# The mixing stage's normalised image turned whole in fp32, with its high and low parts split after the turn, and the value weight held in three tiles

## The chip, the cores and the metric

The kernel runs on one core of one Trainium2 chip. The metric is the device time of one execution in microseconds (us), taken as the median of the runs; lower is better. Engines are named as in the profile: PE is TensorE (matmuls, with PEld for its weight loads), DVE is VectorE, ACT is ScalarE, POOL is GpSimd, and SP issues most DMAs.

## The reference

A small vision tower runs on 32 images of 128 tokens and 192 channels: a mixing block, an expert block, a second attention and a feed-forward block. Only the mixing block is touched. For each image it computes, in the reference's terms:

```
h  = depthwise conv over the tokens, then h @ pw_w.T + pw_b, layer norm, relu
xn = layernorm(h) * ln_w                                     # 128 x 192
S  = softmax over t of causal (xn*W_qk[i]) (xn*W_qk[i]).T / sqrt(192)     # 12 heads
out = concat_i( S_i @ (xn - mean(wte)) / (row + 1) ) @ W_o.T        # 12*192 -> 192
h  = h + out
```

The kernel takes `W_o` into the values first: `g = xn @ W_o'`, 128 x 2304 with 192 columns for each head, and then adds twelve products `probs_t[i].T @ g[i]` up in one PSUM bank. The constant part, `mean(wte)`, comes off at the end for all images at once ("fix"). The product for `g` needs nearly fp32 precision and is done in fp32r with each operand as high part plus low part: high x high, low x high and high x low.

## The kernel before, in words

The mixing stage (`mixing_phase`) is one block in which each engine has its own program, written out by hand; semaphores are the only order between engines, and each engine runs its own list strictly in turn. A step `k` treats several images at once: scores and value products of image k, the weights' transposes and attend of image k-1, the normalised transposes of image k+1, and the pointwise product of image k+2.

PE in a step (`step` in the tensor program) does the scores (L614, L617), the twelve transposes of the weights (L626), the pointwise product (L583, L584), the transposes of the normalised image (L595, L603), the value products (L637, L638) and attend (L643). A product of fp32 operands shows as two instructions in the profile, one of fp32r operands and a transpose as one.

Three PSUM banks, `ring[0]` to `ring[2]`, carry both the transposed weights and the value products. Their turns are counted by `bank_free[i]`, which ACT raises after it has copied a bank out (`take_probs_t` L510, `take_g` L524), and DVE for `ring[0]` after the copy into `xs` (L359). The value products come in five column groups, four of 512 and one of 256, in the banks `G_BANK = (1, 2, 0, 1, 2)`: banks 1 and 2 are used twice, so the fourth group waits for ACT's `take_g` of the first and the fifth for that of the second. The second use of a bank is behind the product of the third group:

```
for j in range(5):
    wait_bank(b, used[b] + (1 if j >= 3 else 0))
    for i in range(4): ...   # L637
    ...                      # L638
```

ACT in a step copies the three banks of transposed weights, computes the exponentials of head group 0 (L516), copies the transposed image out of `o_ps` (`take_xt`, L504), computes group 1, copies value groups 0 and 1 (L524), computes group 2, and copies value groups 2 to 4 with the relu of image k+2 ahead of the fourth. At the step's end it writes the high part of the next normalised image (`high_part`, L498, L499).

DVE in a step adds image k-2's result to `h`, runs three convolution pieces (L315), each followed by the row maxima of one head group (L371), copies `xs` (L359), does the two layer norms of image k+2 with the scaling of image k+1 (`scale_0`, L363) between them, inverts the row sums, and writes the low part of the normalised image (`low_part`, L351, L353). POOL does the square roots (L254, L258), half of the scaling (L262), the normalising of the weights (L268) and two accumulating DMAs of the embedding table per step (L250).

The normalised image is split before it is turned. `xn` holds, side by side, high part, low part, and the last 64 channels of each twice; three fp32r transposes give the three stationary tiles `xs` of the value products, and four fp32r products with the identity give the sum of both parts, `xt`, for the scores. The value weight `w5` has five tiles, built at the start from three raw loads by ACT (L566), DVE (L444) and POOL (L294).

At the end, DVE sums `w5` over the heads (`sum_heads`, L452, four tiles) and the embedding table; PE multiplies the mean with these sums (L703 to L706), and DVE and POOL add the fix to all images.

Of the kernel before, what the change touches and what calls it, by code (L numbers as in the profile page):

```python
# [57 lines left out]
def mixing_phase(nc, io, keep):  # L58
# [3 lines left out]
    with ExitStack() as ctx:  # L62
# [16 lines left out]
        w5 = sb("w5", [L, 5, GW], F32R)  # L79
# [18 lines left out]
        xn = [sb(f"xn{q}", [L, 2 * D + 2 * L], F32R) for q in range(2)]  # L98
        xs = [sb(f"xs{q}", [L, 3, L], F32R) for q in range(2)]
# [14 lines left out]
        wo_sum = sb("wo_sum", [L, 4, D])  # L114
# [132 lines left out]
        def _(pool):  # L247
# [56 lines left out]
        def _(dve):  # L304
# [186 lines left out]
        def _(act):  # L491
# [85 lines left out]
        def _(pe):  # L577
# [1201 lines left out]
```

## Time and profile before

| | |
|---|---|
| median of 3 runs | 1089.76 us (1089.47 to 1090.37) |
| profiled execution, its time | 1092.5 us |
| its span, first to last instruction | 1090.7 us |
| PE busy | 1003.3 us, 92% of the span |
| DVE, ACT, POOL busy | 847.3, 596.9, 358.8 us |

The span is what the trace covers; the execution's own time is a little longer. A busy share is an average over four stages with different limits, and the mixing stage is the first and longest. In a timeline each line gives the start, the time to the end of the last of the merged instructions, the engine, the source line and the operation, with the idle time ahead of it and what ended that idle time in brackets where there was any. Starts of PE instructions follow each other more closely than their durations, since they are pipelined; the spacing of starts is what one costs.

### The profile page before, as it was taken

The numbers are of one execution on the slowest core, as the hardware profiler recorded it, in microseconds if no ns is written. First come the engines' busy times: TensorE is split into PE (matmuls) and PEld (weight loads), VectorE is DVE, ScalarE is ACT, GpSimd is POOL, SyncE is SP. The second block draws the span as 40 slices with busy tenths as digits, with TensorE's granted clock in tenths as the row PEclk, the third lists the DMA queues.
The fourth block names the chain that finished last, engine by engine and source line by source line (L and its number), as shares of the span: only waits on it lengthen the run. The fifth ranks groups of instructions, "written<-read, shape, count | busy, mean of one in ns | idle before, by whom it ended". The sixth has DMA issues, their size and how long they took to land. (4 is left out here: it accounts for less than half of the span.)

```text
span 1090.7 us, 21455 instructions
## 1 busy us (share of the span) xinstructions
PE 1003.3 (92%) x7940; PEld 844.7 (77%) x7940; DVE 847.3 (78%) x2313; ACT 596.9 (55%) x1794; POOL 358.8 (33%) x280
## 2 busy tenths in 40 slices
PE   1499999999999999999995899997899999879998
PEld 1368778777777777787774789997788888779998
DVE  7688888888888888887788876683677777478884
ACT  1456556556556466465452556553555666455654
POOL 2364464565555554444324212211111111011110
PEclk9699999999999999999997899998899999989999
DMA  7965546446446454000001800000100000000000
GB/s 174 221 121 113 97 78 117 90 85 116 83 92 116 74 101 87 1 1 1 1 1 10 239 2 1 2 5 18 52 2 3 2 3 2 2 8 23 29 31 29
DMA packets 25298, 60.92 MB, mean 56 GB/s; under 512 B 3446, under 2 KB 16363, under 8 KB 24812
## 3 DMA queue, kind: packets, MB, share of 16 engines
q0 software_dynamic: 7056, 38.54, 18.5%
q1 hardware_dynamic: 18140, 21.02, 7.9%
q8 instruction: 64, 1.05, 0.4%
q14 instruction: 38, 0.31, 0.1%
HBM read 56.11 MB, written 3.15 MB: 54 GB/s over the span
## 5 line engine op out<-in xcount | busy, mean ns | idle before, releaser
L637 PE MATMUL ring<-w,xs 128*128 128x512 f32 (+1 forms) x640 | 165.9, 381 | 1.0 <-DVE xs L359 0.6
L516 ACT ACTIVATE probs<-s_ps,nmax 128x128 f32<-128x128 f32 x384 | 140.9, 430 | 7.9 <-DVE nmax L371 7.9
L637 PEld LDWEIGHTS ring<-w,xs 128*128 128x128 f32 x640 | 113.0, 191 | 29.2 <-DVE xs L359 7.2
L643 PE MATMUL o_ps<-g,probs_t 128*128 128x192 f32 x768 | 132.8, 330 | 0.9 <-ACT probs_t L510 0.9
L510 ACT ACTIVATE probs_t<-ring 128x512 f32<-128x512 f32 x96 | 50.6, 598 | 147.2 <-PE ring L626 147.2
L643 PEld LDWEIGHTS o_ps<-g,probs_t 128*128 128x128 f32 x768 | 126.8, 193 | 1.3 <-issue 1.3
L1193 PE MATMUL hid_ps_f<-xs_f,w 128*128 128x256 f32 x768 | 121.5, 290 | 6.2 <-DVE xs_f L948 6.2
L1112 ACT ACTIVATE gf_f<-hid_ps_f,b 128x256 f32<-128x256 f32 x192 | 79.7, 466 | 82.3 <-PE hid_ps_f L1195 81.9
L1193 PEld LDWEIGHTS hid_ps_f<-xs_f,w 128*128 128x128 f32 x768 | 108.0, 195 | 6.8 <-issue 3.8
L254 POOL TENSOR_TENSOR rstd<-mv,nhalf 128x1 f32<-128x1 f32 x32 | 55.4, 1732 | 172.6 <-DVE mv L324 172.6
L268 POOL TENSOR_TENSOR probs<-probs,rinv 128x1536 f32<-128x1536 f32 x32 | 88.1, 2753 | 52.2 <-DVE rinv L379 52.2
L516 ACT ACTIVATION_READ_ACCUMULATOR probs<-s_ps,nmax 128x1 f32 x384 | 103.7, 270 | 0.0
L371 DVE CUSTOM_DVE_ANT_0 s_ps<-s_ps,mask 128x128 f32<-128x128 f32 x384 | 98.6, 316 | 5.4 <-PE s_ps L617 5.4
L888 POOL TENSOR_TENSOR rstd_f<-mv_f,nhalf 128x2 f32<-128x2 f32 x32 | 29.3, 915 | 221.1 <-DVE mv_f L931 221.1
L954 DVE TENSOR_TENSOR gl_f<-gf_f,gh_f 128x512 fp32r<-128x512 f32 x96 | 70.6, 746 | 33.6 <-ACT gh_f L1117 31.6
L614 PE MATMUL s_ps<-ys,xt 128*128 128x512 f32 x192 | 89.6, 604 | 3.6 <-POOL ys_half L262 2.7
L1504 ACT ACTIVATE probs_t_a<-bank_a 128x384 f32<-128x384 f32 x128 | 55.6, 489 | 62.5 <-PE bank_a L1565 62.4
L351 DVE SCALAR_TENSOR_TENSOR xn<-hc,rstd,xn 128x192 fp32r<-128x192 f32 x32 | 79.9, 2497 | 12.3 <-ACT xn L499 12.3
L524 ACT ACTIVATE g<-ring 128x512 f32<-128x512 f32 (+1 forms) x160 | 87.9, 617 | 0.5 <-PE ring L638 0.5
L1430 DVE TENSOR_REDUCE nmax_a<-bank_a 128x3 f32<-128x384 f32 x128 | 62.4, 551 | 20.5 <-PE bank_a L1550 20.5
L315 DVE SCALAR_TENSOR_TENSOR conv<-x_pad,taps,conv 96x512 f32<-96x512 f32 (+1 forms) x108 | 73.6, 698 | 4.7 <-ACT conv L531 4.7
L1207 PE MATMUL out_ps_f<-w,gh_f 128*128 128x384 f32 x384 | 72.8, 337 | 3.0 <-DVE h L963 3.0
(190 smaller groups left out, 2156.2 us busy)
## 6 DMA issues: line engine op xcount, KB each, us to landing
wte_acc<-in_wte POOLq DMA_DIRECT2D x49, 768.0 KB, 9.7
cls_a<-in_a SPq DMA_DIRECT2D x10, 576.0 KB, 10.1
out<-h SPq DMA_DIRECT2D x16, 192.0 KB, 2.0
x_pad<-in_x SPq DMA_DIRECT2D x2, 1152.0 KB, 31.1
raw<-in_ffn_w SPq DMA_DIRECT2D x4, 384.0 KB, 7.3
g<-in_w_o SPq DMA_DIRECT2D x1, 1152.0 KB, 9.9
g<-in_w_o SPq DMA_DIRECT2D x2, 576.0 KB, 14.4
probs<-in_w_o SPq DMA_DIRECT2D x1, 1152.0 KB, 21.7
```

The costliest lines, as they stand in the source:

```text
L268: nc.gpsimd.tensor_tensor(probs[:, q], probs[:, q], rinv[:, q, :, None].to_broadcast([L, H, L]), ALU.mult).then_inc(probs_ready, 1)
L315: nc.vector.scalar_tensor_tensor(dst, x_pad[:, c, first:last, t:t + L], taps[:, c, t:t + 1], dst, ALU.mult, ALU.add).then_inc(conv_step, 1)
L351: nc.vector.scalar_tensor_tensor(xn[q][:, D:2 * D], hc[:, q], rstd2[:, q:q + 1], f32(xn[q][:, 0:D]), ALU.mult, ALU.subtract).then_inc(xn_l ...
L371: ins = nc.vector.tensor_tensor_reduce(head, head, mask[:], 1.0, 3e38, ALU.add, ALU.min, nmax[:, q, HG * j + i:HG * j + i + 1])
L516: ins = nc.scalar.activation(probs[:, q, i, :], s_ps[:, j, L * (i % HG):L * (i % HG) + L], ACT.Exp, bias=nmax[:, q, i:i + 1], scale=-1.0, ...
L524: nc.scalar.activation(g[q][:, lo:hi], ring[G_BANK[j]][:, 0:hi - lo], ACT.Copy).then_inc(bank_free[G_BANK[j]], 1)
L614: nc.tensor.matmul(s_ps[:, j, :], xt[q][:, 0, :], ys[:, HG * j:HG * j + HG, :].rearrange("p h l -> p (h l)"), start=True, stop=False)
L637: nc.tensor.matmul(ring[b][:, 0:hi - lo], stack[i], w5[:, i, lo:hi], start=(i == 0), stop=False)
L643: ins = nc.tensor.matmul(o_ps[:, 0:D], probs_t[:, j, :], g[q][:, D * j:D * j + D], start=(j == 0), stop=(j == H - 1))
L1112: ins = nc.scalar.activation(gf[:, c, :], hid_ps[i][:, T2 * (c % 2):T2 * (c % 2) + T2], ACT.Gelu, bias=b1[:, c:c + 1])
L1193: nc.tensor.matmul(bank[:, at:at + T2], w1[:, s, cols], xs[q][:, s % 3, :], start=(s == 0), stop=False)
L1207: nc.tensor.matmul(out_ps[:, i, 0:2 * D], gh[q][:, c, t], w2[:, c].rearrange("f s d -> f (s d)"), start=(c == 0), stop=False, skip_group_c ...
```

## The change: what it does

The normalised image stays in fp32 and is turned by two fp32 transposes into `o_ps`: channels 0 to 127, and channels 128 to 191 twice, one below the other. The split into high and low part is made after the turn: ACT copies `o_ps` twice, into `xt` (fp32, for the scores) and into `xs_hi` (fp32r), and DVE subtracts `xs_hi` from `o_ps` into `xs_lo`. The transposes into `ring[0]` and the copy into `xs` are gone. Attend, which writes `o_ps` again, now waits for `xs_lo` and no longer for `xt`.

The value weight has three tiles: high and low part of channels 0 to 127, and `ENDS`, which holds the last 64 channels' high part in one half of its rows and low part in the other, exchanged at column 1280 (`ODD`). The low part of the image times the high part of the weight's last channels then needs 64 rows, the lower for some column groups and the upper for others. `open_bank` runs that product first in each bank; groups 0 and 1, and groups 2 and 3, are opened together, and `fill_bank` adds the four 128-row products. The five column groups and their banks are in the same order of banks, with other columns. Building the weight needs three loads, two conversions on ACT and three subtracts on DVE; POOL's part is gone, as are one sum over heads and one fix product.

```diff
-w5 = sb("w5", [L, 5, GW], F32R)
+w3 = sb("w3", [L, 3, GW], F32R)
...
-xn = [sb(f"xn{q}", [L, 2 * D + 2 * L], F32R) for q in range(2)]
-xs = [sb(f"xs{q}", [L, 3, L], F32R) for q in range(2)]
+xn = [sb(f"xn{q}", [L, 2 * L]) for q in range(2)]
+xs_hi = [sb(f"xs_hi{q}", [L, 2, L], F32R) for q in range(2)]
+xs_lo = [sb(f"xs_lo{q}", [L, 2, L], F32R) for q in range(2)]
...
-WO_ROWS = ([(0, 128, 0)], [(128, 192, 0), (0, 64, 64)], [(64, 192, 0)])
-raw = [g[0][:, :], g[1][:, :], probs[:].rearrange("p a h l -> p (a h l)")[:, 0:GW]]
+WO_ROWS = ([(0, 128, 0)], [(128, 192, 0), (128, 192, 64)])
+WO_LOADS = 3
+raw = [g[0][:, :], g[1][:, :]]
...
-G_COLS = [(j * BANK, min((j + 1) * BANK, GW)) for j in range(5)]
+ODD = 2 * BANK + 256
+G_COLS = ((0, BANK), (ODD, ODD + BANK), (BANK, 2 * BANK), (ODD + BANK, GW), (2 * BANK, ODD))
+HI, LO, ENDS = 0, 1, 2
...
-    pool.wait_ge(w_hi, 2)
-    nc.gpsimd.tensor_tensor(w5[0:64, 4, :], raw[1][0:64], f32(w5[0:64, 1, :]), ALU.subtract).then_inc(w_lo, 1)
...
     def low_part(k, q):
-        dve.wait_ge(xn_hi, 2 * k + 2)
-        nc.vector.scalar_tensor_tensor(xn[q][:, D:2 * D], hc[:, q], rstd2[:, q:q + 1], f32(xn[q][:, 0:D]),
-                                       ALU.mult, ALU.subtract).then_inc(xn_lo, 1)
-        nc.vector.scalar_tensor_tensor(twice(xn[q], 1), hc[:, q, None, L:D].to_broadcast([L, 2, 64]),
-                                       rstd2[:, q:q + 1], f32(twice(xn[q], 0)), ALU.mult,
-                                       ALU.subtract).then_inc(xn_lo, 1)
-    def take_xs(k, q):
-        dve.wait_ge(xs_in_bank, k + 1)
-        nc.vector.tensor_copy(xs[q][:].rearrange("p a b -> p (a b)"), ring[0][:, 0:3 * L]).then_inc(bank_free[0], 1)
+        dve.wait_ge(xs_hi_ready, k + 1)
+        nc.vector.tensor_tensor(xs_lo[q][:].rearrange("p c l -> p (c l)"), o_ps[:, 0:2 * L],
+                                f32(xs_hi[q][:]).rearrange("p c l -> p (c l)"), ALU.subtract).then_inc(xs_lo_ready, 1)
...
-        if k == 0:
-            low_part(1, 1)
...
-            take_xs(k + 1, 1 - q)
+            low_part(k + 1, 1 - q)
...
-        if ahead2:
-            low_part(k + 2, q)
...
-    nc.vector.memset(f32(w5[64:128, 4, :]), 0.0).then_inc(w_pad, 1)
...
-    convolve(1, 7, 9)
+    convolve(1, 7, TAP_STEPS)
+    dve.wait_ge(wqk_sq, 2)
+    scale_0(0, 0)
     low_part(0, 0)
-    convolve(1, 9, TAP_STEPS)
-    dve.wait_ge(wqk_sq, 2)
-    take_xs(0, 0)
-    scale_0(0, 0)
...
-    dve.wait_ge(w_in, 16 * 4)
+    dve.wait_ge(w_in, 16 * WO_LOADS)
     dve.wait_ge(w_hi, 1)
-    nc.vector.tensor_tensor(w5[:, 3, :], raw[0], f32(w5[:, 0, :]), ALU.subtract).then_inc(w_lo, 1)
+    nc.vector.tensor_tensor(w3[:, LO, :], raw[0], f32(w3[:, HI, :]), ALU.subtract).then_inc(w_lo, 1)
+    dve.wait_ge(w_hi, 2)
+    for rows, cols in ((slice(64, 128), slice(0, ODD)), (slice(0, 64), slice(ODD, GW))):
+        nc.vector.tensor_tensor(w3[rows, ENDS, cols], raw[1][rows, cols], f32(w3[rows, ENDS, cols]),
+                                ALU.subtract).then_inc(w_lo, 1)
     convolve(2, 0, 6)
...
-        rows = 64 if i == 3 else L
-        src = f32(w5[0:rows, (0, 2, 3, 4)[i], :]).rearrange("p (h d) -> p d h", h=H)
-        nc.vector.tensor_reduce(wo_sum[0:rows, i, :], src, AX.X, ALU.add).then_inc(wo_summed, 1)
+        src = f32(w3[:, i, :]).rearrange("p (h d) -> p d h", h=H)
+        nc.vector.tensor_reduce(wo_sum[:, i, :], src, AX.X, ALU.add).then_inc(wo_summed, 1)
...
-    sum_heads(2)
-    sum_heads(3)
+    sum_heads(ENDS)
...
-        nc.scalar.activation(xn[q][:, 0:D], hc[:, q], ACT.Identity, scale=rstd2[:, q:q + 1]).then_inc(xn_hi, 1)
-        nc.scalar.activation(twice(xn[q], 0), hc[:, q, None, L:D].to_broadcast([L, 2, 64]), ACT.Identity,
-                             scale=rstd2[:, q:q + 1]).then_inc(xn_hi, 1)
+        nc.scalar.activation(xn[q][:, 0:D], hc[:, q], ACT.Identity, scale=rstd2[:, q:q + 1]).then_inc(xn_ready, 1)
+        nc.scalar.activation(xn[q][:, D:2 * L], hc[:, q, L:D], ACT.Identity,
+                             scale=rstd2[:, q:q + 1]).then_inc(xn_ready, 1)
     def take_xt(k, q):
         act.wait_ge(xt_in_bank, k + 1)
         nc.scalar.activation(xt[q][:].rearrange("p c l -> p (c l)"), o_ps[:, 0:2 * L],
                              ACT.Copy).then_inc(xt_ready, 1)
+        nc.scalar.activation(xs_hi[q][:].rearrange("p c l -> p (c l)"), o_ps[:, 0:2 * L],
+                             ACT.Copy).then_inc(xs_hi_ready, 1)
...
-    act.wait_ge(w_in, 16 * 4)
-    for i in range(3):
-        nc.scalar.activation(w5[:, i, :], raw[i], ACT.Copy).then_inc(w_hi, 1)
+    act.wait_ge(w_in, 16 * WO_LOADS)
+    nc.scalar.activation(w3[:, HI, :], raw[0], ACT.Copy).then_inc(w_hi, 1)
+    nc.scalar.activation(w3[:, ENDS, :], raw[1], ACT.Copy).then_inc(w_hi, 1)
...
-    def transpose_xn(k, q, used, back2):
-        pe.wait_ge(xn_lo, 2 * k + 2)
-        wait_bank(0, used)
-        for i in range(3):
-            ins = nc.tensor.transpose(ring[0][:, L * i:L * i + L].bitcast(F32R), xn[q][:, L * i:L * i + L],
-                                      identr[:])
-        ins.then_inc(xs_in_bank, 1)
+    def transpose_xn(k, q, back2):
+        pe.wait_ge(xn_ready, 2 * k + 2)
         if back2:
             pe.wait_ge(h_added, k - 2)
         for c in range(2):
-            for part in range(2):
-                at = (D, L)[c] * part + (0, 2 * D)[c]
-                ins = nc.tensor.matmul(o_ps[:, L * c:L * c + L], xn[q][:, at:at + L], identr[:],
-                                       start=(c == 0 and part == 0), stop=(c == 1 and part == 1),
-                                       skip_group_check=True)
+            ins = nc.tensor.transpose(o_ps[:, L * c:L * c + L], xn[q][:, L * c:L * c + L], ident[:])
         ins.then_inc(xt_in_bank, 1)
...
-    def value_products(k, q, used, start):
-        pe.wait_ge(bank_free[0], start)
-        stack = [xs[q][:, i, :] for i in (0, 1, 2, 0)]
-        for j in range(5):
-            lo, hi = G_COLS[j]
-            b = G_BANK[j]
-            wait_bank(b, used[b] + (1 if j >= 3 else 0))
-            for i in range(4):
-                nc.tensor.matmul(ring[b][:, 0:hi - lo], stack[i], w5[:, i, lo:hi], start=(i == 0), stop=False)
-            nc.tensor.matmul(ring[b][:, 0:hi - lo], xs[q][:, 1, :], w5[:, 4, lo:hi], start=False,
-                             stop=True).then_inc(g_in_bank, 1)
+    def open_bank(q, j, used):
+        lo, hi = G_COLS[j]
+        at = 64 * (j % 2)
+        wait_bank(G_BANK[j], used)
+        nc.tensor.matmul(ring[G_BANK[j]][:, 0:hi - lo], xs_lo[q][at:at + 64, 1, :], w3[at:at + 64, ENDS, lo:hi],
+                         start=True, stop=False)
+    def fill_bank(q, j):
+        lo, hi = G_COLS[j]
+        dst = ring[G_BANK[j]][:, 0:hi - lo]
+        nc.tensor.matmul(dst, xs_hi[q][:, 0, :], w3[:, HI, lo:hi], start=False, stop=False)
+        nc.tensor.matmul(dst, xs_hi[q][:, 0, :], w3[:, LO, lo:hi], start=False, stop=False)
+        nc.tensor.matmul(dst, xs_lo[q][:, 0, :], w3[:, HI, lo:hi], start=False, stop=False)
+        nc.tensor.matmul(dst, xs_hi[q][:, 1, :], w3[:, ENDS, lo:hi], start=False, stop=True).then_inc(g_in_bank, 1)
+    def value_products(k, q, used):
+        pe.wait_ge(xs_lo_ready, k + 1)
+        open_bank(q, 0, used[1])
+        open_bank(q, 1, used[2])
+        fill_bank(q, 0)
+        fill_bank(q, 1)
+        open_bank(q, 2, used[0])
+        open_bank(q, 3, used[1] + 1)
+        fill_bank(q, 2)
+        fill_bank(q, 3)
+        open_bank(q, 4, used[2] + 1)
+        fill_bank(q, 4)
...
-        if isinstance(k, int) and k == 0:
-            pe.wait_ge(w_lo, 2)
-            pe.wait_ge(w_pad, 1)
-        value_products(k, q, (b0 + n + m, b1 + n, b2 + n), b0)
-        if back1:
+            transpose_xn(k + 1, 1 - q, k > 1)
+        if k == 0:
+            pe.wait_ge(w_lo, 3)
+        value_products(k, q, (b0 + n, b1 + n, b2 + n))
+        if k > 0:
             if ahead1:
-                pe.wait_ge(xt_ready, k + 2)
+                pe.wait_ge(xs_lo_ready, k + 2)
...
-    nc.tensor.matmul(fix_ps, avg[:, 0, :], wo_sum[:, 0, :], start=True, stop=False)
-    nc.tensor.matmul(fix_ps, avg[:, 1, :], wo_sum[:, 1, :], start=False, stop=False)
-    nc.tensor.matmul(fix_ps, avg[:, 0, :], wo_sum[:, 2, :], start=False, stop=False)
-    nc.tensor.matmul(fix_ps, avg[0:64, 2, :], wo_sum[0:64, 3, :], start=False, stop=True).then_inc(fix_in_bank, 1)
+    nc.tensor.matmul(fix_ps, avg[:, 0, :], wo_sum[:, HI, :], start=True, stop=False)
+    nc.tensor.matmul(fix_ps, avg[:, 0, :], wo_sum[:, LO, :], start=False, stop=False)
+    nc.tensor.matmul(fix_ps, avg[:, 1, :], wo_sum[:, ENDS, :], start=False, stop=True).then_inc(fix_in_bank, 1)
```

## Rows read from the trace of the kernel before

**Rows 1.** The page's first part: busy time, share of the span, instructions.

```profile
PE 1003.3 (92%) x7940; PEld 844.7 (77%) x7940; DVE 847.3 (78%) x2313; ACT 596.9 (55%) x1794; POOL 358.8 (33%) x280
```

**Rows 2.** Timeline of PE in a middle step: start us, length us, line.

```profile
291.21 2.74 PE L614 MATMUL s_ps<-ys,xt 128*128 128x512 f32 x6
293.88 1.98 PE L617 MATMUL s_ps<-ys_half,xt 64*128 64x512 f32 x6
295.79 1.53 PE L626 MATMUL ring<-ident,probs 128*128 128x128 f32 x12
297.16 0.49 PE L583 MATMUL y_ps<-pw,conv 97*128 97x192 f32 x2
...
297.68 0.51 PE L595 MATMUL ring<-identr,xn 128*128 128x128 f32 x3
...
298.49 1.14 PE L637 MATMUL ring<-w,xs 128*128 128x512 f32 x4
...
302.12 1.09 PE L637 MATMUL ring<-w,xs 128*128 128x512 f32 x4
...
303.88 4.06 PE L643 MATMUL o_ps<-g,probs_t 128*128 128x192 f32 x24
307.78 2.74 PE L614 MATMUL s_ps<-ys,xt 128*128 128x512 f32 x6
```

**Rows 3.** Timeline of PE, the scores that begin steps 2 and 30.

```profile
76.17 2.74 PE L614 MATMUL s_ps<-ys,xt 128*128 128x512 f32 x6
...
539.35 2.74 PE L614 MATMUL s_ps<-ys,xt 128*128 128x512 f32 x6
```

**Rows 4.** Timeline of ACT in the same middle step.

```profile
296.49 1.57 ACT L510 ACTIVATE probs_t<-ring 128x512 f32<-128x512 f32 x3 [4.22 <-PE ring L626]
...
299.31 0.42 ACT L504 ACTIVATE xt<-o_ps 128x256 f32<-128x256 f32 x1
299.57 0.42 ACT L516 ACTIVATE probs<-s_ps,nmax 128x128 f32<-128x128 f32 x1
...
300.94 1.16 ACT L524 ACTIVATE g<-ring 128x512 f32<-128x512 f32 x2
```

**Rows 5.** Timeline of all engines in step 30, the second use of bank 1.

```profile
549.08 1.16 ACT L524 ACTIVATE g<-ring 128x512 f32<-128x512 f32 x2
...
549.80 1.20 PE L637 MATMUL ring<-w,xs 128*128 128x512 f32 x4
```

**Rows 6.** Timeline at the stage's end, the fix products of 128 and 64 rows.

```profile
578.63 0.49 PE L705 MATMUL s_ps<-wo_sum,hc 128*128 128x192 f32 x2
579.05 0.59 PE L706 MATMUL s_ps<-wo_sum,hc 64*128 64x192 f32 x2
```

**Rows 7.** The page's costliest groups: busy us, mean ns, idle before and its releaser.

```profile
L351 DVE SCALAR_TENSOR_TENSOR xn<-hc,rstd,xn 128x192 fp32r<-128x192 f32 x32 | 79.9, 2497 | 12.3 <-ACT xn L499 12.3
```

**Rows 8.** The page's DMA issues: KB each, median us from issue to landing.

```profile
g<-in_w_o SPq DMA_DIRECT2D x2, 576.0 KB, 14.4
probs<-in_w_o SPq DMA_DIRECT2D x1, 1152.0 KB, 21.7
```

**Rows 9.** Timeline at the start: the weight's conversion, and the scores of step 1.

```profile
33.47 4.14 ACT L566 ACTIVATE w<-g 128x2304 fp32r<-128x2304 f32 x2 [5.27 <-DMA probs<-in_w_o]
...
57.72 2.81 PE L614 MATMUL s_ps<-ys,xt 128*128 128x512 f32 x6 [0.91 <-issue]
```

**Rows 10.** Timeline at the stage's end: sums over heads, first fix product, last addition.

```profile
568.94 8.05 DVE L452 TENSOR_REDUCE wo_sum<-w 128x192 f32<-128x2304 f32 x2
...
577.87 0.59 PE L703 MATMUL s_ps<-wo_sum,hc 128*128 128x192 f32 x2 [3.17 <-DVE hc L476]
...
591.98 0.36 DVE L456 TENSOR_TENSOR h<-h,ytmp 128x192 f32<-128x192 f32 x1
```

**Rows 11.** Windows: us, busy us (count) by engine, granted clock, DMA share, GB/s.

```profile
952.00:955.00 3.00, 1.85 (x10) 1.29 (x9) 0.71 (x2) 0.00 (x0) 0.00 (x0) 1.00 0.00 0
...
580.00:582.00 2.00, 0.89 (x4) 0.90 (x5) 1.97 (x2) 0.00 (x0) 2.00 (x2) 0.50 0.00 0
```

More of the change, by code:

```diff
@@ L113, in mixing_phase @@
         nneg = sb("nneg", [L, 1])
-        wo_sum = sb("wo_sum", [L, 4, D])
+        wo_sum = sb("wo_sum", [L, 3, D])
         wte_sum, fix = ypre, ytmp
@@ L137, in mixing_phase @@
         w_lo = sem("w_lo")
-        w_pad = sem("w_pad")
         tap0_ready = sem("tap0_ready")
@@ L150, in mixing_phase @@
         hc_ready = sem("hc_ready")
-        xn_hi = sem("xn_hi")
-        xn_lo = sem("xn_lo")
-        xs_in_bank = sem("xs_in_bank")
+        xn_ready = sem("xn_ready")
         xt_in_bank = sem("xt_in_bank")
-        xs_ready = sem("xs_ready")
+        xs_hi_ready = sem("xs_hi_ready")
+        xs_lo_ready = sem("xs_lo_ready")
         xt_ready = sem("xt_ready")
@@ L191, in mixing_phase @@
         FIRST_LOADS = 11
-        def twice(x, part):
-            return x[:, 2 * D + L * part:2 * D + L * part + L].rearrange("p (a d) -> p a d", a=2)
         def conv_done(k):
@@ L289, in _ @@
             rstd_2(1, 1)
-            pool.wait_ge(w_in, 16 * 4)
+            pool.wait_ge(w_in, 16 * WO_LOADS)
             for n in range(NACC):
                 pool.dma_start(wte_acc[:, n], wte_v[n]).then_inc(wte_in[n], 16)
-            pool.wait_ge(w_hi, 2)
-            nc.gpsimd.tensor_tensor(w5[0:64, 4, :], raw[1][0:64], f32(w5[0:64, 1, :]), ALU.subtract).then_inc(w_lo, 1)
             for k in range(B):
@@ L460, in _ @@
             nc.vector.memset(share[:], 1.0 / VOCAB).then_inc(share_set, 1)
-            nc.vector.memset(avg[0:64, 1, :], 0.0).then_inc(avg_taken, 1)
             sum_heads(0)
@@ L475, in _ @@
             nc.vector.tensor_copy(avg[64:128, 1, :], y_ps[64:128, 1:2].to_broadcast([64, L])).then_inc(avg_taken, 1)
-            nc.vector.tensor_copy(avg[0:64, 2, :], y_ps[0:64, 2:3].to_broadcast([64, L])).then_inc(avg_taken, 1)
+            nc.vector.tensor_copy(avg[0:64, 1, :], y_ps[0:64, 2:3].to_broadcast([64, L])).then_inc(avg_taken, 1)
             inverse_sum(31, 1)
@@ L569, in _ @@
             tap0(2)
-            act.wait_ge(w_lo, 2)
-            act.wait_ge(w_hi, 3)
+            act.wait_ge(w_lo, 3)
             for k in range(B):
@@ L645, in attend, with step @@
                 ins.then_inc(pv_ready, 1)
-            def step(k, q, ahead2, ahead1, back1, b0, b1, b2, after):
+            def step(k, q, ahead2, ahead1):
+                b0, b1, b2 = (2 * k - 1, 3 * k - 1, 3 * k - 1) if k > 0 else (0, 0, 0)
+                n = 1 if k > 0 else 0
                 scores(k, q)
-                n = 0
-                if back1:
+                if k > 0:
                     transpose_probs(k - 1, 1 - q, (b0, b1, b2))
-                    n = 1
                 if ahead2:
                     pointwise(k + 2, q)
-                m = 0
                 if ahead1:
-                    transpose_xn(k + 1, 1 - q, b0 + n, after)
-                    m = 1
-                if isinstance(k, int) and k == 0:
-                    pe.wait_ge(w_lo, 2)
-                    pe.wait_ge(w_pad, 1)
-                value_products(k, q, (b0 + n + m, b1 + n, b2 + n), b0)
-                if back1:
+                    transpose_xn(k + 1, 1 - q, k > 1)
+                if k == 0:
+                    pe.wait_ge(w_lo, 3)
+                value_products(k, q, (b0 + n, b1 + n, b2 + n))
+                if k > 0:
                     if ahead1:
-                        pe.wait_ge(xt_ready, k + 2)
+                        pe.wait_ge(xs_lo_ready, k + 2)
                     else:
@@ L674, in _ @@
             pe.wait_ge(identr_ready, 1)
-            transpose_xn(0, 0, 0, False)
+            transpose_xn(0, 0, False)
             pointwise(1, 1)
-            step(0, 0, True, True, False, 1, 0, 0, False)
-            step(1, 1, True, True, True, 3, 2, 2, False)
-            for k in range(2, B - 1):
-                step(k, k % 2, k + 2 < B, True, True, 3 * k, 3 * k - 1, 3 * k - 1, True)
+            for k in range(B - 1):
+                step(k, k % 2, k + 2 < B, True)
             scores(31, 1)
-            transpose_probs(30, 0, (93, 92, 92))
-            value_products(31, 1, (94, 93, 93), 93)
+            transpose_probs(30, 0, (61, 92, 92))
+            value_products(31, 1, (62, 93, 93))
             pe.wait_ge(share_set, 1)
@@ L696, in _ @@
             attend(30, 0)
-            pe.wait_ge(avg_taken, 4)
-            pe.wait_ge(wo_summed, 4)
+            pe.wait_ge(avg_taken, 3)
+            pe.wait_ge(wo_summed, 3)
             pe.wait_ge(exp_ready, 3 * B)
             fix_ps = s_ps[:, 0, 0:D]
-            nc.tensor.matmul(fix_ps, avg[:, 0, :], wo_sum[:, 0, :], start=True, stop=False)
-            nc.tensor.matmul(fix_ps, avg[:, 1, :], wo_sum[:, 1, :], start=False, stop=False)
-            nc.tensor.matmul(fix_ps, avg[:, 0, :], wo_sum[:, 2, :], start=False, stop=False)
-            nc.tensor.matmul(fix_ps, avg[0:64, 2, :], wo_sum[0:64, 3, :], start=False, stop=True).then_inc(fix_in_bank, 1)
-            transpose_probs(31, 1, (95, 95, 95))
-            pe.wait_ge(bank_free[0], 96)
+            nc.tensor.matmul(fix_ps, avg[:, 0, :], wo_sum[:, HI, :], start=True, stop=False)
+            nc.tensor.matmul(fix_ps, avg[:, 0, :], wo_sum[:, LO, :], start=False, stop=False)
+            nc.tensor.matmul(fix_ps, avg[:, 1, :], wo_sum[:, ENDS, :], start=False, stop=True).then_inc(fix_in_bank, 1)
+            transpose_probs(31, 1, (63, 95, 95))
+            pe.wait_ge(bank_free[0], 64)
             pe.wait_ge(bank_free[1], 96)
```

## The prediction

> **What bounds the kernel now.** First the page: TensorE (PE) is busy 92% of the span, VectorE (DVE) 78%, ScalarE (ACT) 55% [rows 1]. The change lies in the mixing stage alone, so I read that stage and not the average. The PE timeline of one middle step [rows 2] is a closed row: scores from 291.21, the transposes of the attention weights from 295.79, the pointwise product from 297.16, the transposes of the normalised image from 297.68, the 25 value products from 298.49, attend from 303.88, and the next scores at 307.78, with no idle note anywhere. The step repeats: its scores start at 76.17 in step 2 and at 539.35 in step 30 [rows 3], so 28 steps take 463.2 us, 16.54 us each. In these steps PE is the bound, and its time shortens if its work shrinks, until something else is late.
>
> What would be late next is read from ACT [rows 4]. It waits 4.22 us for the first transposed weights, copies them from 296.49, and then runs without a gap: four exponentials, the copy `take_xt` at 299.31, four more from 299.57, and at 300.94 the first copy of value products (`take_g`). This chain hangs on PE's transposes, 5.15 us from 295.79 to 300.94, and no speed of PE behind the transposes moves it. Where PE really met it, in step 30, which has no pointwise product, ACT started that copy at 549.08 and PE went on into the same bank at 549.80 [rows 5]: bank 1 is usable 0.72 us after the copy starts. In the middle step that is 300.94 + 0.72 = 301.66, and PE wants bank 1 again (fourth column group) at 302.12. The cover is 0.46 us.
>
> **The change, part by part.** Times below count from the start of a step's scores (291.21 = 0), in which PE's weights transpose starts at 4.58 and `take_g` at 9.73.
>
> *Transposes.* Seven fp32r transposes go (297.68 to 298.49, 0.81 us, 0.115 each) and two fp32 ones come. The twelve fp32 transposes of the weights take 295.79 to 297.16, 0.114 each, so two cost 0.23 and PE gains 0.58 us.
>
> *Value products.* There were 25 and there are 25, but four of the 512-wide ones now work on 64 rows, two by two on opposite halves. What a pair costs shows in the scores: three full fp32 products take 2.67 us (291.21 to 293.88), three 64-row ones of the same width, of which two lie on opposite halves, 1.91 (to 295.79). Two thirds of 2.67 is 1.78, so the pair does run side by side, and some 0.13 to 0.2 us goes in and out of the 64-row form. The fix products show that price again: two steps of one full product take 578.63 to about 578.96 at 0.163 each (24 of the same size take 3.90 in attend), and the 64-row product starts at 579.05, 0.09 late [rows 6]. I take 0.1 us per change of form, bounds 0 and 0.2. The new order has six changes in a step, 0.6 us, against two overlaps of about 0.24 (15 products in 298.49 to 302.12 are 0.242 each). By itself PE's work falls by 0.58 + 0.48 - 0.6 = about 0.46 us, with bounds of the changes of 1.06 saved and 0.14 lost.
>
> The Trainium skill (TensorEngine Tiling (Array Packing), Key Properties) says that changing the tiling mode drains TensorE. By pairing alone the step below would be 17.35 us, by that rule it is longer; the 0.09 us agrees with a drain of that kind.
>
> *The order of the banks.* Before, bank 1 was filled, then bank 2, then bank 0, and only then bank 1 again: bank 0's five products (about 1.2 us) stood between. Now banks 1 and 2 are filled, bank 0 is opened, and the fourth group opens bank 1 again at once, as half of the second pair, ahead of bank 0's four products. Its wait asks for the same `take_g` of the first group. PE arrives at it so: two transposes end at 6.47 + 0.23 = 6.70; bank 2 is free of its weights copy at about 6.9 (296.49 + 1.57 = 298.06); the first pair and two changes 0.44; eight products 1.94; the opening of bank 0 and a change 0.34. That is 9.6.
>
> *ACT.* `take_xt` is followed by a second copy of the same 128x256, `xs_hi`. The first holds ACT 0.26 us (299.31 to 299.57); I take 0.26 for the second (bounds 0.2 and 0.42, the duration shown in the row). It stands ahead of `take_g`, which moves from 9.73 to 9.99, and bank 1 is usable at 9.99 + 0.72 = 10.71. PE waits about 1.1 us there, with all that is queued behind: the fourth opening, groups 2 to 4, attend, and the next scores. What PE gained ahead of this point is lost in the wait.
>
> *The step after.* 10.71 + opening 0.24 + eight products 1.94 + last opening 0.12 + four 256-wide products 0.44 (the fifth bank took 302.12 to 303.88 less 1.21 = 0.55 for five) + attend 3.90 = 17.35, and three changes of form behind the wait, 0.3: **17.65 us**, 1.11 more than 16.54. Bounds 17.29 (no price of a change, xs_hi at 0.2) and 18.11 (0.2 each, xs_hi at 0.42): +0.75 to +1.57. Over 28 steps +31.1 us (+21 to +44).
>
> *DVE.* The two low-part instructions and the 384-wide copy go (the first alone 79.9 us in all, 2.50 each [rows 7]), one subtract of 128x256 from PSUM comes. This is at least 2.5 us a step on an engine that PE does not wait for in these steps; I cost it at nothing. The new subtract waits for `xs_hi` until about 8.8. Behind it on DVE stand the layer-norm of the image two ahead and `scale_0` of the next one; POOL's square root, ACT's relu (ahead of its last two `take_g`) and the next scores wait for these, the last at 17 and more, and DVE's 2.5 us in hand are more than the wait. Should that cover be gone, each us late there is a us of the step. Attend now waits for this subtract too, which is done at about 9.2; attend comes at about 13.7.
>
> *Start.* The third load of the value weight goes. It lands 21.7 us after its issue, two loads of half its size 14.4 us after theirs [rows 8]. ACT's conversion starts at 33.47, released by the third load [rows 9], which was thus issued near 11.8; the other two, issued just ahead of it, land by about 26. ACT's third conversion (4.14/2 = 2.07 us) and POOL's subtract go too, two half-height subtracts (about 2.6 us together) come to DVE. The chain from conversion to step 1 (scores at 57.72) moves forward by up to 33.5 - 26 = 7.5; POOL's embedding transfers, which gate step 1, start earlier by less. I take -6.5 us, bounds -7.5 and -3.
>
> *End.* DVE's four sums over heads become three. Two of them, 8.05 us from 568.94, hold up the averages for which PE then idles 3.17 us to 577.87; the stage ends at 591.98 + 0.36 [rows 10]. Without one (4.03 us) PE's attend of image 30 is late next, about 1 us before DVE's averages were; one fix product goes (0.4) and ACT's copy adds 0.3. The longer steps 30 and 31 lie beside DVE's sums. I take -4.2 us, bounds -6 and -2.
>
> *Sum.* +31.1 - 6.5 - 4.2 = +20.4 us. The profiled execution took 1092.5 us for a span of 1090.7, and would take 1112.9; the median of the runs is 1089.76, so **1110 us**.
>
> **Rivals.**
> 1. *PE's saving arrives.* If bank 1 were free when PE asks for it, that is if ACT's first `take_g` ended before 9.6 and not at 10.7, the step would be 16.54 - 0.46 = 16.1 and the sum -12.9 - 10.7 = -23.6: 1066 us. For it: PE is full in every step of rows 2. Against it: ACT runs without a gap from PE's transposes on and gets one copy more.
> 2. *Changes of form cost twice as much.* At 0.2 each and `xs_hi` at 0.42, 18.11 us a step: +44 - 10.7 = +33: 1123.
> 3. *TensorE's clock falls in the new waits.* With 1.1 us idle in each step, the 2.7 us of products behind it would run at 1.2 instead of 2.4 GHz: +2.7 us a step, +76 on top, about 1186. The windows speak against it: from 952 to 955 us PE is busy only 1.85 of 3 us and the granted clock stays at 1.00; at 580 to 582 it is 0.50, but there PE had stood still for 3.17 us [rows 10, 11]. The Trainium skill (TensorE: Matmul & The Clock Gate, A second HAM failure mode: psum-queue depth-cycling) describes just such a fall from short idles while PSUM banks are cycled; by it 1186, by the row 1110.
> 4. *The gains at both ends are larger and the step's loss smaller*, so that they cancel: +21 - 7.5 - 6 = +7.5 is the end of my bounds, and no change needs 7.5 us beyond it.
>
> **How the numbers follow.** A measurement of this kernel tells about 0.2% (2.2 us) from no change. Forecast 0.78, rival 1 0.08, rival 2 0.08, rival 3 0.03, rival 4 0.03. The bounds give 1097 (+7.5) to 1123 (+33); this range leaves out rivals 1, 3 and 4, 0.14. Faster 0.09 (rival 1 and a little of 4), same 0.03, slower 0.88.
>
> **What would show it.** In the new trace: a wait of PE at the fourth opening, for ACT's `g`, of about 1.1 us in each step from 2 to 29, none in the step before; scores 17.65 us apart; `take_g` 5.41 us behind the weights transposes; transposes of 0.23 us for the image; the openings on opposite halves starting together; DVE with gaps; step 1's scores near 51; the granted clock at 1.00. I am wrong if PE still runs without a gap, or if ACT's first copy ends before PE has filled its first two banks.

## The result, and the profile after

The changed kernel takes 1121.51 us (median of four runs, 1120.38 to 1123.10), the kernel before 1089.62 us in the same series: a ratio of 1.0292, 95% interval 1.0275 to 1.0308. The forecast was 1110 us in a range of 1097 to 1123, slower with a chance of 0.88. The profiled execution of after took 1123.1 us for a span of 1121.3, so the span is 30.6 us longer, of which 20.4 were forecast.

The page's first part, and one of its costliest groups (busy us, mean ns, idle before and its releaser):

```profile
PE 1018.8 (91%) x7778; PEld 817.5 (73%) x7778; DVE 786.0 (70%) x2248; ACT 601.9 (54%) x1825; POOL 352.0 (31%) x279
...
L607 PE MATMUL ring<-w,xs_lo 64*128 64x512 f32 (+1 forms) x160 | 61.4, 476 | 33.7 <-ACT g L508 30.7
```

Against [rows 1], DVE lost 61 us of work, and PE gained 15.5 with fewer instructions. The new thing is the last line: the 160 openings, the 64-row products, have 33.7 us of idle time ahead of them, nearly all of it for ACT's copies `g`.

The scores that begin steps 1, 2 and 30, from PE's timeline, against [rows 3, 9]:

```profile
50.35 2.74 PE L588 MATMUL s_ps<-ys,xt 128*128 128x512 f32 x6
...
69.66 2.74 PE L588 MATMUL s_ps<-ys,xt 128*128 128x512 f32 x6
...
573.43 2.74 PE L588 MATMUL s_ps<-ys,xt 128*128 128x512 f32 x6
```

This splits the 30.6 us by place. Up to step 2 the kernel is 76.17 - 69.66 = 6.51 us earlier. The 28 steps from 2 to 30 take 503.77 us, 17.99 each instead of 16.54: +40.6. From step 30 to the stage's end (621.87 + 0.36, below) it is 48.80 us instead of 592.34 - 539.35 = 52.99: -4.2. The phases behind the stage start 1.06 us later after its end and are 0.35 shorter. Sum +30.6. The 28 steps are steady; the other three parts are read from one execution of each kernel (see experiments 7 and 8).

One middle step on PE (start us, length us; in brackets idle before and its releaser), with [rows 2] as the step before:

```profile
213.59 2.74 PE L588 MATMUL s_ps<-ys,xt 128*128 128x512 f32 x6
...
219.54 0.49 PE L566 MATMUL y_ps<-pw,conv 97*128 97x192 f32 x2
...
220.20 0.38 PE L579 MATMUL o_ps<-ident,xn 128*128 128x128 f32 x2
220.51 0.50 PE L607 MATMUL ring<-w,xs_lo 64*128 64x512 f32 x2
220.93 0.50 PE L613 MATMUL ring<-w,xs_hi 128*128 128x512 f32 x1
221.27 0.40 PE L614 MATMUL ring<-w,xs_hi 128*128 128x512 f32 x1
...
222.67 0.40 PE L616 MATMUL ring<-w,xs_hi 128*128 128x512 f32 x1
222.99 0.49 PE L607 MATMUL ring<-w,xs_lo 64*128 64x512 f32 x1
224.31 0.49 PE L607 MATMUL ring<-w,xs_lo 64*128 64x512 f32 x1 [0.83 <-ACT g L508]
224.73 0.50 PE L613 MATMUL ring<-w,xs_hi 128*128 128x512 f32 x1
225.07 0.40 PE L614 MATMUL ring<-w,xs_hi 128*128 128x512 f32 x1
...
226.47 0.40 PE L616 MATMUL ring<-w,xs_hi 128*128 128x512 f32 x1
226.79 0.38 PE L607 MATMUL ring<-w,xs_lo 64*128 64x256 f32 x1
227.10 0.39 PE L613 MATMUL ring<-w,xs_hi 128*128 128x256 f32 x1
227.33 0.27 PE L614 MATMUL ring<-w,xs_hi 128*128 128x256 f32 x1
...
227.68 4.07 PE L633 MATMUL o_ps<-g,probs_t 128*128 128x192 f32 x24
231.58 2.74 PE L588 MATMUL s_ps<-ys,xt 128*128 128x512 f32 x6
```

Two things are to be seen. The closed row is open: the fourth opening waits 0.83 us for `g`. Its partner in the second pair (222.99) has already run alone by then, so this pair does not run side by side. And each change of form widens the spacing of starts: full products follow each other at 0.233, but an opening's first full product comes 0.42 behind it (224.73), the next 0.34 behind that (225.07), and the next opening 0.32 behind a full product (226.79).

ACT in the same step, against [rows 4]:

```profile
218.87 1.57 ACT L494 ACTIVATE probs_t<-ring 128x512 f32<-128x512 f32 x3 [4.83 <-PE ring L600]
...
221.68 0.42 ACT L486 ACTIVATE xt<-o_ps 128x256 f32<-128x256 f32 x1
221.95 0.43 ACT L488 ACTIVATE xs_hi<-o_ps 128x256 fp32r<-128x256 f32 x1
222.21 0.43 ACT L500 ACTIVATE probs<-s_ps,nmax 128x128 f32<-128x128 f32 x1
...
223.58 1.17 ACT L508 ACTIVATE g<-ring 128x512 f32<-128x512 f32 x2
```

`xs_hi` holds ACT for 0.26 us (221.95 to 222.21), and `take_g` starts 9.99 into the step.

PE's own waits in the middle steps (70 to 560 us; total, times, longest) and one step in the windows' columns of [rows 11]:

```profile
PE ring L607 <- ACT g L508: 22.3, 27, 0.8
```

```profile
213.59:231.58 17.99, 17.16 (x82) 11.85 (x80) 12.60 (x41) 10.02 (x38) 8.88 (x7) 1.00 0.48 89
```

The wait comes 27 times, once at each fourth opening that lies in this window. PE is idle for 0.83 of 17.99 us, and the granted clock stays at 1.00.

### The profile page after: what moved, and what is told of

The parts are those of the page before. It is cut to its first block and busy times, and to the rows that moved or that the text cites. A ratio compares the mean times of both kernels' runs of the same rounds, so it can differ in the third digit from the quotient of the medians.

```text
span 1121.3 us, 21093 instructions
## 1 busy us (share of the span) xinstructions
PE 1018.8 (91%) x7778; PEld 817.5 (73%) x7778; DVE 786.0 (70%) x2248; ACT 601.9 (54%) x1825; POOL 352.0 (31%) x279
## 3 DMA queue, kind: packets, MB, share of 16 engines
q8 instruction: 63, 1.03, 0.4%
## 5 line engine op out<-in xcount | busy, mean ns | idle before, releaser
L633 PE MATMUL o_ps<-g,probs_t 128*128 128x192 f32 x768 | 130.2, 326 | 1.0 <-ACT probs_t L494 1.0
L252 POOL TENSOR_TENSOR rstd<-mv,nhalf 128x1 f32<-128x1 f32 x32 | 60.2, 1882 | 212.4 <-DVE mv L320 212.4
L633 PEld LDWEIGHTS o_ps<-g,probs_t 128*128 128x128 f32 x768 | 124.2, 190 | 1.2 <-issue 1.2
L500 ACT ACTIVATION_READ_ACCUMULATOR probs<-s_ps,nmax 128x1 f32 x384 | 106.8, 278 | 0.0
L311 DVE SCALAR_TENSOR_TENSOR conv<-x_pad,taps,conv 96x512 f32<-96x512 f32 (+1 forms) x108 | 98.6, 931 | 3.1 <-ACT conv L515 3.1
L607 PE MATMUL ring<-w,xs_lo 64*128 64x512 f32 (+1 forms) x160 | 61.4, 476 | 33.7 <-ACT g L508 30.7
L607 PEld LDWEIGHTS ring<-w,xs_lo 64*128 64x128 f32 x160 | 24.2, 185 | 73.8 <-ACT g L508 40.9
L613 PE MATMUL ring<-w,xs_hi 128*128 128x512 f32 (+1 forms) x160 | 70.3, 439 | 0.0
```

Source lines behind the costliest of these rows:

```text
L311: nc.vector.scalar_tensor_tensor(dst, x_pad[:, c, first:last, t:t + L], taps[:, c, t:t + 1], dst, ALU.mult, ALU.add).then_inc(conv_step, 1)
L500: ins = nc.scalar.activation(probs[:, q, i, :], s_ps[:, j, L * (i % HG):L * (i % HG) + L], ACT.Exp, bias=nmax[:, q, i:i + 1], scale=-1.0, ...
L607: nc.tensor.matmul(ring[G_BANK[j]][:, 0:hi - lo], xs_lo[q][at:at + 64, 1, :], w3[at:at + 64, ENDS, lo:hi], start=True, stop=False)
L633: ins = nc.tensor.matmul(o_ps[:, 0:D], probs_t[:, j, :], g[q][:, D * j:D * j + D], start=(j == 0), stop=(j == H - 1))
```

## The experiments

The theory: each step of after is 9.99 (ACT's chain to `take_g`) + 0.73 (until the bank may be opened) + 7.27 (what PE has behind it), and both the order of the openings and the price of the 64-row form make it longer than before. A "trip" is the way into the 64-row form and out again. Rivals: the wait alone (then the form is cheap and moving the wait is enough), the form alone, or the extra copy on ACT. A step's length is the time from the scores of step 2 to those of step 30, divided by 28 (the starts stand in a table behind experiment 8); ratios are to the kernel before, with 95% intervals.

**1. The fourth opening moved behind the third group.**

```diff
-open_bank(q, 3, used[1] + 1)
 fill_bank(q, 2)
+open_bank(q, 3, used[1] + 1)
 fill_bank(q, 3)
```

> The changed kernel with one line moved: the fourth group's 64-row opening stands behind the third group's four products instead of ahead of them; nothing else. Theory (PE waits at the fourth opening for ACT's first copy of value products, and each trip into the 64-row form and back costs about 0.38 us): PE comes to the fourth opening at about 10.9 us after the scores, ACT has freed the bank at 10.7, so the wait of 0.8 us is gone, but there are now four trips instead of three; the step is 17.3 us instead of 18.0, the time 1102 us. Rival a (all of the loss is the order of the banks, the 64-row products are nearly free): 16.4 us a step, 1077. Rival b (the wait is not what makes the step long): 18.0 us or more, 1121 or slower.

Measured: 1101.51 us, ratio 1.0100 (1.0081 to 1.0119), a step of 17.33 us. PE's timeline from the third opening on:

```profile
232.34 0.50 PE L607 MATMUL ring<-w,xs_lo 64*128 64x512 f32 x1
232.77 0.50 PE L613 MATMUL ring<-w,xs_hi 128*128 128x512 f32 x1
...
233.89 0.50 PE L607 MATMUL ring<-w,xs_lo 64*128 64x512 f32 x1
```

The wait is gone, and 0.66 us of a step with it; 0.79 stays, without any idle note. Four trips into the 64-row form (one pair, three singles) remain: the wait alone is not the cause.

**2. Openings over all 128 rows, order as in the change.** The second tile of `xs_lo` has zeros in rows 64 to 127, so the extra rows add nothing to the sums; the weight's low part lies in its rows 64 to 127 for all columns. The diff shows the product alone; besides, the zeros are set once, and DVE's subtract is made in two, the second over 64 rows.

```diff
-matmul(ring[...], xs_lo[q][at:at + 64, 1, :], w3[at:at + 64, ENDS, lo:hi], ...)
+matmul(ring[...], xs_lo[q][:, 1, :], w3[:, ENDS, lo:hi], ...)
```

> The changed kernel with all products of 128 rows: the lower half of xs_lo's second tile is set to zero once, ENDS keeps its high part in the upper half of the rows for all columns, and the openings run over all 128 rows; the order of openings and fills stays. Theory (the price is in the changes of form, not in the rows): the wait at the fourth opening stays and grows to about 1.3 us, since PE comes earlier and ACT frees the bank at the same 10.7 us; behind it the step is shorter by the 0.68 us that the form costs there: 17.3 us a step, 1102 us. Rival a (64-row pairs save time, so taking them away costs): 18.0 to 18.2 us, 1121 to 1127.

Measured: 1103.14 us, 1.0115 (1.0095 to 1.0134), a step of 17.39 us. PE's timeline around the wait, and the next scores:

```profile
216.32 0.40 PE L609 MATMUL ring<-w,xs_lo 128*128 128x512 f32 x1
217.89 0.50 PE L609 MATMUL ring<-w,xs_lo 128*128 128x512 f32 x1 [1.17 <-ACT g L511]
...
224.57 1.88 PE L591 MATMUL s_ps<-ys,xt 128*128 128x512 f32 x4
```

PE reaches the wait earlier and waits longer, 1.17 us, but behind it the products run through: from the fourth opening to the next scores it is 6.68 us instead of 7.27. That accounts for the 0.60 us a step by which the same order is shorter without the 64-row form; what lies ahead of the wait does not count. It is still 0.85 above before, with the wait: the form alone is not the cause either.

**3. As 2, and each bank opened right before its own products.**

```diff
 open_bank(q, 0, used[1])
-open_bank(q, 1, used[2])
 fill_bank(q, 0)
+open_bank(q, 1, used[2])
 fill_bank(q, 1)
 open_bank(q, 2, used[0])
-open_bank(q, 3, used[1] + 1)
 fill_bank(q, 2)
+open_bank(q, 3, used[1] + 1)
 fill_bank(q, 3)
```

> As the kernel with all products of 128 rows, and each bank is opened just ahead of its own four products, bank after bank as before the change. Theory: PE comes to bank 1 again at 10.34 us and waits only 0.4 for ACT (10.72); step 16.4 us, 1076 us: under the kernel before. Rival (fp32 transposes, the second copy on ACT or DVE's later subtract make the step long by themselves): above 16.54 us a step, 1080 or more.

Measured: 1077.77 us, 0.9879 (0.9854 to 0.9903), a step of 16.48 us. The fourth opening still meets ACT, for less:

```profile
225.13 0.50 PE L609 MATMUL ring<-w,xs_lo 128*128 128x512 f32 x1 [0.24 <-ACT g L511]
```

With the form gone and most of the wait, the step is back at that of before (16.54), and the gains of the start and the end remain. What is left of the wait costs more than its note of 0.24: experiment 5, in which ACT alone differs, is 0.51 us a step shorter.

**4. The change, with ACT's first `take_g` ahead of the second four exponentials.**

```diff
+take_g(k, q, 0)
 exps(k, q, 1)
 for j in range(5):
-    take_g(k, q, j)
+    if j > 0:
+        take_g(k, q, j)
...
```

> The changed kernel with one edit on ACT: the first copy of value products comes ahead of the second group of exponentials, not behind it; PE's program is that of the changed kernel. Theory: bank 1 is free at about 9.4 us, PE does not wait, the second pair runs side by side; the step is 16.7 us, 1085 us, and what is left over the 16.0 of PE's work without 64-row products is the price of three trips. Rival a (64-row products nearly free): 15.9 us, 1063. Rival b (the exponentials moved back by 0.5 us are late for something else): above 17.3 us.

Measured: 1084.40 us, 0.9938 (0.9920 to 0.9957), a step of 16.70 us. ACT's copy, and then PE's third and fourth opening, now side by side:

```profile
225.61 0.66 ACT L508 ACTIVATE g<-ring 128x512 f32<-128x512 f32 x1
```

```profile
226.40 0.50 PE L609 MATMUL ring<-w,xs_lo 64*128 64x512 f32 x2
226.83 0.51 PE L615 MATMUL ring<-w,xs_hi 128*128 128x512 f32 x1
```

The copy is 1.37 us earlier in the step (8.62 instead of 9.99) and PE has no wait. The step falls by 1.29, more than the 0.83 of the idle note, since the third opening no longer stands alone in front of it: the fourth came 1.32 us behind it and now starts with it. 0.16 us above before stays, with the pairs at their best: two pairs, one single.

**5. Edits 3 and 4 together.**

> All products of 128 rows, bank after bank, and ACT's first copy of value products ahead of the second group of exponentials: the two remedies together. Theory: PE never waits; a step is PE's own work, 6.83 us to the first product, twenty of 512 and five of 256 columns (5.3 us), attend 3.9: 16.0 us a step, 1064 us, 12 us under the kernel with 128 rows alone (which still waits 0.24 us a step). Against the kernel with only ACT's copy moved (16.70 us a step) it shows what three trips into the 64-row form cost beyond the two products that the pairs save: 0.7 us. Rival (something else, DVE or POOL, is late at 16.5 us): 1076.

Measured: 1067.02 us, 0.9789 (0.9763 to 0.9816), a step of 15.97 us. A window of 16 us, and the start of the products:

```profile
320.00:336.00 16.00, 16.00 (x81) 12.15 (x81) 13.18 (x42) 10.80 (x39) 8.90 (x7) 1.00 0.54 99
```

```profile
326.26 0.49 PE L571 MATMUL y_ps<-pw,conv 97*128 97x192 f32 x2
...
326.92 0.38 PE L584 MATMUL o_ps<-ident,xn 128*128 128x128 f32 x2
327.06 0.48 PE L611 MATMUL ring<-w,xs_lo 128*128 128x512 f32 x1
327.38 0.39 PE L617 MATMUL ring<-w,xs_hi 128*128 128x512 f32 x1
327.61 0.39 PE L618 MATMUL ring<-w,xs_hi 128*128 128x512 f32 x1
```

PE is busy all of the time, as before the change, with 0.57 us less to do: from the pointwise products to the first value product it is 0.80 us instead of 1.33 [rows 2], and the 25 products take 0.06 less (the step of [rows 2] is 16.57 us long). This version beats both kernels. It also prices the pairing: 25 full products in 15.97 us, against 16.70 in experiment 4, where two of five openings lie beside another (0.233 each saved). Three trips thus cost 0.73 + 0.47 = 1.20 us, 0.40 each; experiment 1, with one pair fewer and one trip more, is 0.63 us above 4: 0.63 - 0.23 = 0.40 again.

**6. The `xs_hi` copy made by DVE.**

```diff
-nc.scalar.activation(xs_hi[q]..., o_ps[:, 0:2 * L], ACT.Copy)...
+dve.wait_ge(xt_ready, k + 1)
+nc.vector.tensor_copy(xs_hi[q]..., o_ps[:, 0:2 * L])...
```

> The changed kernel with the copy into xs_hi made by DVE, right ahead of its subtract, in place of ACT. Theory (ACT's chain to the first copy of value products sets when bank 1 is free, and the second copy lengthens it by 0.26 us): bank 1 free at 10.45 us in place of 10.72, step 17.72, 1114 us. Rival a (the copy is hidden, PE's wait is for something else): 1121. Rival b (DVE is late now, since it waits and copies in the middle of its list): above 1121.

Measured: 1114.62 us, 1.0225 (1.0197 to 1.0253), a step of 17.72 us. The fourth opening:

```profile
220.89 0.49 PE L607 MATMUL ring<-w,xs_lo 64*128 64x512 f32 x1 [0.56 <-ACT g L508]
```

The step and the idle note both fall by 0.27 us. The wait hangs on ACT's chain, and the copy is worth what it holds ACT.

**7. The removed work of both ends put back as dead work:** the load of the weight's third tile (the fourth transfer, since the second tile comes in two), waited for by the conversion, and a fourth sum over heads that nothing reads.

```diff
-WO_ROWS = ([(0, 128, 0)], [(128, 192, 0), (128, 192, 64)])
-WO_LOADS = 3
+WO_ROWS = ([(0, 128, 0)], [(128, 192, 0), (128, 192, 64)], [(64, 192, 0)])
+WO_LOADS = 4
...
 sum_heads(ENDS)
+sum_heads(ENDS, 3)
```

> The changed kernel with two removed pieces put back at the ends of the stage, as dead work: the third load of the value weight (into probs, read by nobody, waited for by ACT, DVE and POOL as before) and a fourth sum over heads at the end. Theory: the steps stay at 17.99 us; step 1's scores come at 56 to 57 us instead of 50.35, and the stretch from step 30's scores to the stage's end takes 52 us instead of 48.8: +9 to +10 us, 1131 us. Rival (what the ends gained came from ACT's third conversion, POOL's subtract and the fix product): step 1 at 52 at most, the end longer by less than 1 us, 1124.

Measured: 1130.22 us, 1.0363 (1.0335 to 1.0391), steps of 17.99 us. The conversion, first in after, then here, and the sums and the stage's end:

```profile
27.29 2.12 ACT L549 ACTIVATE w<-g 128x2304 fp32r<-128x2304 f32 x1 [2.04 <-DMA g<-in_w_o]
...
603.68 4.13 DVE L436 TENSOR_REDUCE wo_sum<-w 128x192 f32<-128x2304 f32 x1
...
621.87 0.36 DVE L440 TENSOR_TENSOR h<-h,ytmp 128x192 f32<-128x192 f32 x1
```

```profile
32.02 2.12 ACT L551 ACTIVATE w<-g 128x2304 fp32r<-128x2304 f32 x1 [6.79 <-DMA probs<-in_w_o]
...
607.22 8.15 DVE L437 TENSOR_REDUCE wo_sum<-w 128x192 f32<-128x2304 f32 x2
...
630.17 0.36 DVE L441 TENSOR_TENSOR h<-h,ytmp 128x192 f32<-128x192 f32 x1
```

The load moves the conversion back by 4.73 us and step 2 from 69.66 to 73.14, 3.48; step 1, at 54.99, came earlier than the 56 to 57 expected. So the load holds the start up, but how much of the 6.51 us is its own is not shown: the other 3.03 us may go with what was not put back (ACT's third conversion, POOL's subtract, the embedding transfers behind it), or be the spread of the landing, which experiment 8 shows to be as large. The sum over heads is confirmed: from step 30 (576.96) to the stage's end it is 53.57 us, 4.77 more than in after.

**8. Edit 4 on the kernel before.**

> The kernel before with ACT's first copy of value products ahead of the second group of exponentials, and nothing of the change. Theory (before, PE came to bank 1 again 0.46 us after it was free, so nothing waited there): no change in steps 2 to 29, 1089 to 1090 us. Rival (ACT's order is worth something by itself, whatever the banks): 1085 or less.

Measured: 1092.05 us, 1.0001 (0.9982 to 1.0021), a step of 16.54 us. Where PE does not wait for `g`, an earlier copy gives nothing; the gain of experiment 4 belongs to the new order of the banks.

The trace shows one thing more. Up to the conversion this kernel's program is that of before, but here the conversion and step 2 start so:

```profile
29.70 4.14 ACT L568 ACTIVATE w<-g 128x2304 fp32r<-128x2304 f32 x2 [1.49 <-DMA probs<-in_w_o]
...
72.42 2.74 PE L616 MATMUL s_ps<-ys,xt 128*128 128x512 f32 x6
```

Against [rows 3, 9] the conversion is 3.77 us earlier and step 2 3.75: the same load took 17.9 us from issue to landing instead of 21.7 [rows 8], and in experiment 7 20.3. In the kernels with one load less (after and experiments 1 to 6) the conversion starts between 25.19 and 27.29. A gain at the start that is read from one pair of traces is that uncertain.

The starts of the scores behind the step lengths, in us:

| | step 2 | step 30 | one step |
|---|---|---|---|
| before | 76.17 | 539.35 | 16.54 |
| after | 69.66 | 573.43 | 17.99 |
| 1, late opening | 66.98 | 552.13 | 17.33 |
| 2, full rows | 68.03 | 555.04 | 17.39 |
| 3, full rows in turn | 66.07 | 527.57 | 16.48 |
| 4, ACT's copy first | 66.69 | 534.29 | 16.70 |
| 5, both | 64.75 | 512.00 | 15.97 |
| 6, `xs_hi` on DVE | 68.67 | 564.83 | 17.72 |
| 7, ends back | 73.14 | 576.96 | 17.99 |
| 8, before, copy first | 72.42 | 535.64 | 16.54 |

## Why the prediction was right

The sign, the mechanism and the place were right; the range held the time near its upper end. By its steps, with the first number the prediction's:

- *ACT.* `xs_hi` 0.26 us, measured 0.26 in the row and 0.27 by experiment 6; `take_g` at 9.99, measured 9.99; bank 1 usable at 10.71, opened at 10.72.
- *The order of the banks.* Wait 1.1, idle note 0.83: they count the same wait differently. The note starts at the end of the opening ahead (222.99 + 0.49, 9.89 into the step); the prediction went by the spacing of starts, by which PE comes there at 9.40 + 0.24 = 9.64 (9.6 forecast) and waits 1.08.
- *The step after.* 17.65, measured 17.99. This is the term that was mis-sized: 6.64 us of products and 0.3 for three changes of form behind the wait, against 7.27 measured. The rows above give the changes there as 0.19 + 0.11 around the fourth opening, 0.09 + 0.19 + 0.11 around the last: 0.69 us, not 0.30. Experiments 1, 4 and 5 give 0.40 for a trip where 0.2 was taken: 0.2 for each change, the end of its bounds. The row that I went by, the fix products of [rows 6], showed half of one change. The line merges two instructions, and both are late: the first by 0.09, the second, alone in a narrower window of the same trace, by 0.10 more (0.27 behind the first, where 128-row ones follow at 0.16):

```profile
579.31 0.32 PE L706 MATMUL s_ps<-wo_sum,hc 64*128 64x192 f32 x1
```

So one change is 0.19; where a single 64-row product lies between two changes, the second delay of the way in and the first of the way out fall on the same spacing (the 0.19 above). The products themselves came at 0.233 and not 0.242 and gave 0.06 back. Over 28 steps the miss of 0.34 is 9.5 us, of 10.2 missed in the whole.
- *Value products.* The prediction let pairing save 0.48 us for 0.6 of changes, and PE's own work fall by 0.46. By experiments 4 and 5 pairing saves 0.47 for 1.2, and in experiment 4, where PE never waits, the step is 0.16 above that of before: in the steps the change would not have paid without the wait either. This is just past the far end of the prediction's bounds (0.14 lost).
- *Transposes.* The turn in fp32 is itself a gain: 0.53 of the 0.57 us a step in experiment 5 lie ahead of the products, where 0.58 was forecast.
- *DVE.* Nothing, as costed: its subtract starts 8.82 into the step (8.8 forecast) and DVE then has time left, though less than the 2.5 us counted on (see the last section).
- *Start.* -6.5, measured -6.51 at step 2. That it fits so closely is luck: in the trace of before the load that went took longest to land (21.7 us, against 20.3 and 17.9 in experiments 7 and 8). Against step 2 of experiment 8 the gain is 2.76. *End.* -4.2, measured -4.2, and experiment 7 shows the sum behind it.
- *Rivals.* The clock did not fall (1.00). Rival 1 has its condition in experiment 4, where bank 1 is free when PE asks for it: 1084 us and not 1066, since its saving counted the changes at half their price. Experiment 5 comes to 1067, but by another way, without the 64-row form; that the figures agree is chance. The price of 0.2 a change, half of rival 2, came true, without the longer `xs_hi` that stood beside it.
- Left open: the 1.06 us between the stage's end and the next phase's first instruction, an idle time of 2.10 us instead of 1.03 that PE's queue ends in both kernels. It does not go with the change: it is 2.10 in experiment 8 too, on the kernel before, and 1.24 in experiment 7.

## What to carry to other kernels

Half-height products that run side by side save their own time only where the engine stays in that form: here a pair of 512-wide ones costs 0.23 + 0.40 = 0.63 us with the way in and out, and two full ones, padded with zeros, 0.47. From these figures I estimate that two such pairs in one trip would just pay (0.47 saved for 0.40); no run here tries it for these products. A bank's second use should be ordered by when its reader will have emptied it, with a bank's worth of other work between; opening it early only to pair it makes everything behind it wait. When the bound engine gets a wait on another's chain, look at that chain's order before its length: moving one copy ahead of four exponentials gave 1.29 us a step, taking a copy away 0.27. And a saving that hangs on when a load lands needs more than one trace of each kernel.

## What the runs showed of the hardware

A DVE instruction beside a POOL instruction on SBUF can be several times as long. Before, the 2.50 us of the low-part instruction [rows 7] were of this kind: at 292.30 it took 2.64 us and ended 0.22 behind a POOL instruction that had begun at 291.97 and took 2.75; at 20.14, beside none, it took 0.42. With it gone the next one takes its place (POOL, then DVE, in after):

```profile
230.56 2.75 POOL L266 TENSOR_TENSOR probs<-probs,rinv 128x1536 f32<-128x1536 f32 x1 [0.94 <-DVE rinv L368]
```

```profile
232.05 1.80 DVE L311 SCALAR_TENSOR_TENSOR conv<-x_pad,taps,conv 96x512 f32<-96x512 f32 x1
...
236.37 0.74 DVE L311 SCALAR_TENSOR_TENSOR conv<-x_pad,taps,conv 96x512 f32<-96x512 f32 x1
```

The same convolution step takes 0.74 us alone, and 1.80 when it starts 1.26 us before POOL's end. From step 2 on all 24 convolution steps of this shape that start inside that POOL instruction take 1.77 to 2.15 us, and the 48 others 0.74 to 0.75. So of the 2.50 us that left DVE, about 1.06 came back. The Trainium skill (SBUF — State Buffer, SBUF: two separate sides) says that a DVE instruction with two SBUF inputs and a GpSimd instruction that reads SBUF shut each other out for a whole instruction. The row comes near that, 0.20 short: 1.26 + 0.74 would be 2.00, and 1.80 was measured.

The two fp32 transposes of the image cost no more than their own spacing. In experiment 5 they start 0.66 us behind the first pointwise product, which is four of those at 0.165. From the first transpose (326.92) to the second value product (327.38) it is 0.46, two transposes at 0.11 and one product at 0.23: the first product starts early, 0.14 behind the first transpose, and the next one is late by as much, 0.32 behind it. Such a start, read alone, would pass for a price; in the trips into the 64-row form every start is late, and the sum with them.
